# Masking every second dense chunk with a penalty from ScalarE that TensorE subtracts, and one table load on ScalarE

**Profiler page.** One profiled execution on the slowest core, in us unless ns is written; L12 is line 12 of the kernel. 1 busy time (PEld: TensorE's weight loads), 2 busy tenths in 40 slices (PEclk: granted clock), 3 DMA queues, 4 the chain that ended last, 5 costly groups with the idle time before them and its releaser, 6 DMA issues.

```text
span 3215.6 us, 44373 instructions
## 1 busy us (share of the span) xinstructions
PE 2407.8 (75%) x10660; PEld 1215.5 (38%) x10848; DVE 2635.3 (82%) x9312; ACT 1945.9 (61%) x5153; POOL 2141.7 (67%) x2084
## 2 busy tenths in 40 slices
PE   4534567777868877788877888678877877788897
PEld 2312223344433444334433444334443433344444
DVE  2799589978889888888989889897989899985442
ACT  2224355556755776567755677567765666667764
POOL 1077777777776777577766777677775777777400
PEclk7656789989998999899989999999989999999997
DMA  2122434444443443345443434334433444445331
GB/s 65 28 58 59 113 102 110 119 114 118 112 116 103 127 117 107 97 113 135 113 114 96 121 110 117 106 107 131 120 96 87 121 122 118 119 115 138 98 100 35
DMA packets 440338, 337.49 MB, mean 105 GB/s; under 512 B 184401, under 2 KB 402193, under 8 KB 440081
## 3 DMA queue, kind: packets, MB, share of 16 engines
q1 hardware_dynamic: 372176, 197.46, 21.7%
q0 software_dynamic: 66560, 136.45, 16.8%
q10 hardware_dynamic: 1344, 0.72, 0.1%
HBM read 299.84 MB, written 34.60 MB: 104 GB/s over the span
## 4 chain that ended last, share of the span: by engine, by line
DVE 41%; PE 36%; issue 11%; ACT 7%; POOL 4%; DMA 1%; SPq 0%; DVEq 0%; another core or an unknown queue 0%; ACTq 0%; POOLq 0%
PE acc L682 14%; DVE dprob L1171 8%; DVE kvo L1182 4%; POOL rows L478 4%; PE L L673 4%; DVE bestf L1151 3%; DVE besti L1040 3%; PE L L686 3%; PE X L488 3%; DVE hot L1146 3%; ACT turned L879 3%; DVE hots L1140 2%; PE S L495 2%; PE X L646 2%; PE X L662 2%
## 5 line engine op out<-in xcount | busy, mean ns | idle before, releaser
L478 POOL DMA_INDIRECT rows<-in_table,idx x2048 | 2111.0, 1031 | 841.5 <-issue 612.3
L682 PE MATMUL acc<-dprob,block_rows 128*128 128x512 f32 x2048 | 1128.2, 634 | 90.3 <-issue 51.7
L1171 DVE SCALAR_TENSOR_TENSOR dprob<-L,dprob 128x512 f32<-128x512 f32 x1024 | 697.0, 682 | 282.1 <-PE L L686 179.6
L855 ACT ACTIVATE dprob<-L 128x512 f32<-128x512 f32 x1024 | 612.9, 600 | 347.8 <-PE L L673 305.6
L879 ACT ACTIVATE turned<-rows,wgt 128x128 f32<-128x128 f32 x2048 | 705.4, 496 | 55.5 <-DMA rows<-in_table,idx 43.1
L673 PE MATMUL L<-tile,spread 128*128 128x512 bf16 x889 | 357.7, 402 | 321.8 <-DVE dprob L1171 319.1
L682 PEld LDWEIGHTS acc<-dprob,block_rows 128*128 128x128 f32 x2048 | 411.0, 204 | 119.3 <-issue 70.2
L686 PE MATMUL L<-tile,spread 128*128 128x512 bf16 x971 | 389.5, 401 | 26.8 <-ACT dprob L855 17.0
L673 PEld LDWEIGHTS L<-tile,spread 128*128 128x128 bf16 x1024 | 104.1, 102 | 613.1 <-DVE dprob L1171 313.6
L1182 DVE TENSOR_REDUCE kvo<-turned 128x128 f32<-128x2048 f32 x128 | 291.5, 2277 | 27.2 <-ACT turned L879 26.9
L709 ACT ACTIVATE wide<-X 128x512 f32<-128x512 f32 (+3 forms) x352 | 164.8, 468 | 154.9 <-PE X L488 122.7
(11 more groups left out here) (143 smaller groups left out, 3029.2 us busy)
## 6 DMA issues: line engine op xcount, KB each, us to landing
block_rows<-in_dense SPq DMA_DIRECT2D x256, 256.0 KB
tile<-split SPq DMA_DIRECT2D x1024, 64.0 KB
rows<-in_table,idx POOLq DMA_INDIRECT x2048
kvp<-kept SPq DMA_DIRECT2D x32, 512.0 KB
split<-stage SPq DMA_DIRECT2D x32, 384.0 KB
rel<-in_rel SPq DMA_DIRECT2D x8, 1024.0 KB, 6.1
kept<-kvo SPq DMA_DIRECT2D x128, 64.0 KB
kept<-dkv SPq DMA_DIRECT2D x64, 128.0 KB
```

The costliest lines, as they stand in the source:

```text
L478: pool.indirect_dma_start(rows[:, G % SLOTS, s, :], None, d["table"], bass.IndirectOffsetOnAxis(idx[b % 2][:, t, k:k + 1], 0)).then_inc(ro ...
L682: mm(acc[:, :], block_rows[:, k % RING, j, :], dprob[v % 3][:, :], start=(v % NCHUNK == 0), stop=(v % NCHUNK == NCHUNK - 1)).then_inc(bloc ...
L855: fn(dprob[n % 3][:, :], at.bank("L", n)[:, :], ACT.Exp).then_inc(at.free("L", n), 1)
L1171: V.scalar_tensor_tensor(mine[:, :], at.bank("D", v)[:, :], float(TOPK) + 0.5, mine[:, :], ALU.is_gt, ALU.mult).then_inc(at.free("D", v), 1)
```

**Old kernel.**

| | before |
|---|---|
| median of the runs | 3213.06 us |
| profiled execution, time / span | 3217.4 us / 3215.6 us |
| VectorE busy | 2635.3 us (82%) |
| TensorE busy | 2407.8 us (75%) |
| GpSimd busy | 2141.7 us (67%) |
| ScalarE busy | 1945.9 us (61%) |
| chain that ended last, by engine | VectorE 41%, TensorE 36%, issue 11%, ScalarE 7%, GpSimd 4% |
| 2048 gathers of GpSimd | 2111.0 us busy, 1031 ns mean, and 612.3 us idle on issue between them; first starts at 150.9 us, last at 3022.5 us |
| table loads of ScalarE | 24 each ahead of lines 713 and 715 and one more, 1283 ns each |

**Reference program.**

```python
scores, idx = jax.lax.top_k(sim, PK_TOPK)                      # 16 best of 64, for both halves
score = (scores[0][..., :, None] + scores[1][..., None, :]).reshape(b, n, HEADS, PK_TOPK * PK_TOPK)
final_scores, pk_idx = jax.lax.top_k(score, FINAL_TOPK)        # 16 best pairs
final_scores = jax.nn.softmax(final_scores, axis=-1)
k = jnp.einsum('bnhk,bnhkd->bnhd', kv_scores, keys_table[ind])
v = jnp.einsum('bnhk,bnhkd->bnhd', kv_scores, values_table[ind])
sim = jnp.where(causal, jnp.einsum('bihd,bjhd->bhij', q, k), neg)
```

**Patch.** The count of an odd chunk (n + 1) is spread one step earlier, beside that of the even chunk n. ScalarE turns it into penalty = relu(512 x (16.5 - count)), which is zero where the pair is kept. TensorE leaves the score bank of the odd chunk open, and adds minus the identity times the penalty to it; ScalarE's exponential of that bank is then the masked value. VectorE's product is left for even chunks alone. ScalarE loads one table set ahead of all its work.

```diff
@@ stage_uses
             yield ("L", n), "L"
-            yield ("D", n), "L"
+            if n % 2 == 0:
+                yield ("D", n + 1), "L"
+                yield ("D", n), "L"
@@ load_tile
-                    at.wait_full(sp, "D", 2 * (u - TILES) + 1)
+                    at.wait_full(sp, "L", 2 * (u - TILES) + 1)
@@ tensor: dense
-                        mm(at.bank("L", n)[:, :], spread[:, n % 2, :], tile[:, u % TILES, :], start=True, stop=True).then_inc(at.full("L", n), 1)
+                        last = mm(at.bank("L", n)[:, :], spread[:, n % 2, :], tile[:, u % TILES, :], start=True, stop=(n % 2 == 0))
+                        if n % 2 == 0:
+                            last.then_inc(at.full("L", n), 1)
...
-                        at.wait_free(pe, "D", v)
+                        at.wait_free(pe, "LD"[v % 2 == 0], v)
...
-                    if n < NB * CHUNKS:
-                        at.wait_room(pe, "D", n)
-                        mm(at.bank("D", n)[:, :], spread[:, 2 + n % 2, :], tile[:, n // 2 % TILES, :], start=True, stop=True).then_inc(at.full("D", n), 1)
+                    if n < NB * CHUNKS and n % 2 == 0:
+                        for k in (n + 1, n):
+                            at.wait_room(pe, "D", k)
+                            mm(at.bank("D", k)[:, :], spread[:, 2 + k % 2, :], tile[:, u % TILES, :], start=True, stop=True).then_inc(at.full("D", k), 1)
+                    elif n < NB * CHUNKS:
+                        at.wait_free(pe, "D", n)
+                        mm(at.bank("L", n)[:, :], minus16[:, :], penalty[:, :], start=False, stop=True).then_inc(at.full("L", n), 1)
@@ scalar: dense
                         fn(dprob[n % 3][:, :], at.bank("L", n)[:, :], ACT.Exp).then_inc(at.free("L", n), 1)
+                        if n % 2 == 0:
+                            at.wait_full(act, "D", n + 1)
+                            fn(penalty[:, :], at.bank("D", n + 1)[:, :], ACT.Relu, bias=steep[:, 0:1], scale=-STEEP).then_inc(at.free("D", n + 1), 1)
@@ scalar: start
+            nc.scalar.preload_act_table_set("natural_log_exp_and_others")
@@ vector: dense
-                    if 0 <= v < NB * CHUNKS:
+                    if 0 <= v < NB * CHUNKS and v % 2 == 0:
```

More of the change, by code:

```diff
@@ L24 @@
 LOW = -3.0e38
+STEEP = 512.0
 STAIR = [(0, 1, 16), (1, 1, 8), (2, 2, 5), (4, 4, 3), (8, 8, 1)]
@@ L268, in tower @@
         picked = sb("picked", [P, DH, NC])
-        ident16 = sb("ident16", [P, P], BF16)
+        ident16, minus16 = sb("ident16", [P, P], BF16), sb("minus16", [P, P], BF16)
+        penalty, steep = sb("penalty", [P, T], BF16), sb("steep", [P, 1])
         spread = sb("spread", [P, 4, P], BF16)
@@ L1187, in _ @@
             mark(V.tensor_copy(causal16[:, :], w["causal"]))
+            mark(V.tensor_scalar(minus16[:, :], w["ident"][:, :], -1.0, None, ALU.mult))
+            mark(V.memset(steep[:, :], STEEP * (TOPK + 0.5)))
             mark(V.tensor_copy(key_at[:, :, :], over(w["iota"][:, :], TOPK)))
```

**Predicted.** The prediction took VectorE to bound the steady stretch, with GpSimd close behind. From 3213 us it took 80 for the steady stretch and 10 for table loads, and added 20 at the end: 3143 us, range 3065 to 3235 us.

**After the run.** New time over old: 1.0245, so slower.

The changed kernel takes 3290.35 us (median of 4 runs, 3287.3 to 3294.7), against 3214.39 us for the kernel before on the same chip: 1.0245 times as long, 95% interval 1.0221 to 1.0269. It is slower by 76 us, where 3143 us was forecast.

The account below looks back on a forecast made before the run.

Parts of the forecast that it names:

- VectorE bounds the steady stretch: Steady stretch: VectorE, busy 355.6 of 400 us, bounds the kernel; taking 349 us of products from it gives about 80 us.
- held back by GpSimd: Steady stretch: GpSimd's 119 us of waits cap the gain, unless its gathers get shorter; about 80 us taken.
- the table loads: Start: table loads between the steps of the first fronts go away, a gain of some 10 us.
- the added work on ScalarE and TensorE: 512 ScalarE passes, 307 us less some 60 us of table loads, and 512 TensorE matmuls, at most 205 us.
- The busy shares: Steady 400 us window: VectorE falls to about 306, ScalarE rises to about 300, TensorE to about 350 at most, becoming busiest.
- a pass at 600 ns: ScalarE: each of the 512 added passes takes about 600 ns, 307 us in all.
- the last sequence: End: TensorE is busy 260.9 of 300 us while VectorE has room; 64 more matmuls cost about 20 us.
- Its way to a slower kernel: Odd steps: late ScalarE penalties hold TensorE and all stages, 0.25 us in each of 512 pairs, near 3271 us; slower 0.25.

**Why the prediction was wrong.**

The main cause of the slowdown is ScalarE's added pass, which turns a count into the penalty. With only that pass cut from 512 columns to 8, every wait and the added matmul kept, the kernel took 3207 us instead of 3290 us: all of the excess over 3214 us went. TensorE's added matmul is the second cost: with it alone cut to 8 columns the kernel took 3249 us.

- The forecast said that VectorE bounds the steady stretch, and that taking 349 us of masking products from it is worth about 80 us, held back by GpSimd. As far as it was measured, that held. With every second product cut to 8 columns and nothing added, the kernel before fell by 74 us, to 3142 us, and GpSimd's share of the chain rose from 4% to 22%. That run took 267 us from VectorE; the relief of the full 349 us was not measured by itself.
- It took the table loads at 10 us. The single load put into the kernel before, and nothing else, gained 8 us, out of 62 us of loads. That held too.
- It let the added work on ScalarE and TensorE cost nothing in the steady stretch, because by busy time both had room: ScalarE was at 266 of 400 us. This step failed. The 512 columns of ScalarE's pass cost 83 us (75 us with the matmul short), and the columns of TensorE's matmul 42 us (33 us with the pass short). The busy shares themselves came out close to the forecast (ScalarE 285 of 400 us where 300 was forecast, VectorE 303 where 306 was), but they were the wrong thing to price by. All engines play one list in order. Work on any of them delays what stands behind it: on ScalarE the scaling of gathered rows, for which GpSimd came to wait 177 us instead of 119 (112 with the pass cut short), and the softmax of the last attention, for which VectorE came to wait 96 us instead of 46. The second wait was still 80 us with the pass cut short, so most of its growth does not come from the columns of the pass.
- The lost time can be followed through GpSimd. From its first gather to its last, 2872 us became 2926 us, 55 us more, and its wait for ScalarE's scaled rows grew by 57 us; from the last gather to the end 193 us became 222 us, and the first gather started 8 us earlier. So in the steady stretch the delay reaches GpSimd through ScalarE's scaling, the work that stands in one list with the added pass.
- Of the time added to an engine or taken from it, 28 to 55% came through. By the durations of the instructions, VectorE's 267 us less gave 74 us (28%); ScalarE's 216 us less (353.6 - 137.5) gave 75 to 83 us (35 to 38%); TensorE's 512 x (393 - 169) ns = 115 us less gave 33 to 42 us (29 to 36%). Operations of one engine overlap in part. By the engine's busy time, which counts an overlap once, VectorE's 257 us gave 74 us (29%), ScalarE's 192 us 83 us (43%), and TensorE's 76 us (2566.6 us, with a tile of zeros for the penalty and all matmuls recorded, against 2490.5 us) 42 us (55%). A trade of 349 us on VectorE against 354 us on ScalarE is then about even at best, and TensorE's 201 us (512 x 393 ns) come on top. As an estimate from the rates by duration: -98 + 129 + 65 - 8 = +88 us, against +76 us measured; the rates are taken from the same kernels, so this is no test of them.
- It took a pass at 600 ns, from the exponential; it took 691 ns. That adds 47 us of ScalarE's time. The Trainium skill, in "ScalarE: Activation LUTs", What ACT_TABLE_LOAD costs, puts an activation with a bias read from a tile 93 ns above one with immediates; here the one with the bias tile took 691 ns and the one without 602 ns, so the trace agrees.
- It charged the last sequence, where TensorE was read as busy 261 of 300 us, 20 us for the added matmuls. From the end of the seventh sequence's last head to that of the eighth's, 275.0 us became 311.4 us, 36 us more and nearly half of the whole loss; the third to the sixth sequence took 382 to 386 us each instead of 369 to 372 us. With the matmul short it was 300.8 us, with ScalarE's pass short 294.7 us, with both short 286.3 us. VectorE's relief by itself gave nothing there (277.1 us). So here too ScalarE's pass, 17 us, was left out of the sum, beside 11 us for the matmul's columns.
- Its way to a slower kernel was a TensorE held up by waiting for the penalty, to 3271 us, at 0.25 us lost in each of 512 pairs. The direction came, the mechanism did not: with the matmul reading a constant tile and waiting for no penalty the kernel took 3294 us, no less than the 3290 us with the wait. TensorE's weight loads waited 63 us in all for the penalty, 0.5 us at most, and with that wait gone the idle time ahead of them was 134 us instead of 140 us.

The sum as the runs give it: 3214 - 74 for VectorE's relief - 8 for the table loads, + 75 for ScalarE's columns, + 42 for TensorE's, leaves 3249 us; the other 41 us up to 3290 us are what the kernel with both additions short had left over. That kernel still had 137.5 us of short passes on ScalarE (which by the rate above would be about 50 us, an estimate), the short matmuls, and the new order of the banks. These three were not taken apart, and whether the new order costs or gains anything by itself stays open. The 74 us come from a run that left 512 short products of 158 ns on VectorE; at its rate the full relief would be worth about 98 us (an estimate), and what is left over would be about 65 us.

The Trainium skill, in "Perfetto Trace Analysis", Identifying the Most-Contended Engine, says to find the engine with the highest occupancy and to optimize it first. The trace agrees for VectorE, at 82%, whose relief was worth 74 us; but on ScalarE, the least busy of the four at 61%, added work cost more for each microsecond (35 to 38% of its duration against 28%), measured in the changed kernel, where VectorE was already relieved.

**What to carry to other kernels.**

Where several engines are 60 to 80% busy and play one interleaved list in order, as here, an engine's idle time is not room: price added work on the less busy engine at about the rate at which relief on the busiest one pays, or more. In this kernel that was about a third of the instructions' durations on each of three engines. Moving work one for one then gains little, and a helper matmul or a second pass on top makes it a loss. The two sides can be priced apart, by cutting an operation to a few columns with all its waits kept: that told the relief (74 us) from the two additions (83 and 42 us), which the busy shares could not. Such a cut leaves the fixed part of an operation in place, here 269 of 691 ns of the pass, so it prices the columns and not the whole operation.

**What the hardware showed beside that.**

- The fixed part of short operations was large: ScalarE's pass on 8 columns took 268 ns against 687 ns on 512 (medians), and VectorE's masking product on 8 columns 158 ns against 683 ns (means).
- On data in a score bank, ScalarE's pass over 128 x 512 took as long (691 ns) as VectorE's masking product of that size (684 ns), so the trade offered no gain in speed. The two operations differ: the pass reads one bank and a bias, the product a bank and a tile.
